# Routed experts in blocks of 256 rows in place of 512 rows

**Profiler page.** The page is one execution under the profiler, slowest core; times in us unless marked ns, Lnnn a source line. Parts: engine busy times, 40 slices in busy tenths (PEclk is TensorE's granted clock), DMA queues, the critical chain, the costliest instruction groups (busy, mean ns, idle before and its releaser), DMA issues.

```text
span 1595.6 us, 38790 instructions
## 1 busy us (share of the span) xinstructions
PE 1344.6 (84%) x10935; PEld 1105.9 (69%) x10935; DVE 1159.9 (73%) x3456; ACT 811.3 (51%) x2045; POOL 919.1 (58%) x1425
## 2 busy tenths in 40 slices
PE   7998888888888888888888888888853878878787
PEld 5777777777777767777776777677642666767676
DVE  8888888888878878888888888887753434433387
ACT  5665555555555555556555555555521434433332
POOL 3465656566555666666665556655552555555555
PEclk9999999999999999999999999989975999988988
DMA  8951112221112112113221111112222444444155
GB/s 232 181 89 42 41 42 49 54 49 40 40 40 40 43 43 40 40 43 64 46 40 40 40 40 45 42 40 41 41 44 77 124 131 126 128 129 121 45 162 148
DMA packets 150450, 114.21 MB, mean 72 GB/s; under 512 B 10484, under 2 KB 138663, under 8 KB 150400
## 3 DMA queue, kind: packets, MB, share of 16 engines
q1 hardware_dynamic: 141312, 96.68, 26.7%
q0 software_dynamic: 9088, 16.94, 3.2%
HBM read 50.13 MB, written 61.08 MB: 70 GB/s over the span
## 4 chain that ended last, share of the span: by engine, by line
PE 35%; DVE 21%; issue 21%; POOL 10%; SPq 7%; DMA 2%; ACT 1%; POOLq 1%; DVEq 1%; another core or an unknown queue 1%
PE head_banks L1356 8%; PE bank L1367 5%; PE bank L1377 4%; DVE pairs L1018 4%; POOL rows_dram L526 4%; DVE pairs L1022 4%; PE bank L1283 3%; PE bank L1284 3%; PE bank L1285 3%; DVE A L1043 3%; SPq L376 2%; DVE pairs L1027 1%; POOL token_rows L507 1%; PE head_banks L1540 1%; DVE xn L865 1%
## 5 line engine op out<-in xcount | busy, mean ns | idle before, releaser
L1018 DVE TENSOR_TENSOR_SCAN pairs<-pairs 128x128 f32<-128x128 f32 x512 | 252.9, 534 | 57.6 <-issue 40.1
L455 POOL TENSOR_SCALAR_AFFINE_SELECT A<-A 128x256 f32<-128x256 f32 x256 | 109.2, 427 | 260.2 <-ACT A L725 260.2
L1283 PE MATMUL bank<-h_hi,big 128*128 128x256 f32 x768 | 245.4, 319 | 3.2 <-DVE h_lo L873 2.9
L623 POOL DMA_INDIRECT y_dram<-pairs,y_row x156 | 157.4, 1009 | 136.3 <-issue 114.8
L1367 PE MATMUL bank<-A,shared 128*64 128x256 f32 (+1 forms) x2048 | 235.3, 353 | 0.0
L1356 PE MATMUL head_banks<-pairs 64*128 64x128 f32 x2048 | 232.0, 304 | 1.6 <-ACT kx L688 1.3
L1022 DVE TENSOR_TENSOR_SCAN pairs<-pairs,cap 128x128 f32<-128x128 f32 x512 | 221.9, 473 | 0.0
L1284 PE MATMUL bank<-h_lo,big 128*128 128x256 f32 x768 | 221.2, 288 | 0.0
L1285 PE MATMUL bank<-h_hi,big 128*128 128x256 f32 x768 | 220.9, 288 | 0.0
L725 ACT ACTIVATE A<-head_banks 128x384 f32<-128x384 f32 x256 | 125.3, 489 | 177.0 <-PE head_banks L1356 177.0
L533 POOL TENSOR_SCALAR pairs<-pairs 128x256 f32<-128x256 f32 x256 | 113.7, 444 | 145.0 <-ACT pairs L662 140.5
(11 more groups left out here) (195 smaller groups left out, 2898.6 us busy)
## 6 DMA issues: line engine op xcount, KB each, us to landing
rows_dram<-pad_row SPq DMA_DIRECT2D x68, 520.0 KB, 7.3
pairs<-rows_dram SPq DMA_DIRECT2D x39, 260.0 KB
pairs<-y_dram SPq DMA_DIRECT2D x16, 512.0 KB, 3.9
pairs<-in_L_ffn_gate_w_dram SPq DMA_DIRECT2D x39, 128.0 KB
pairs<-in_L_ffn_up_w_dram SPq DMA_DIRECT2D x39, 128.0 KB
pairs<-in_L_ffn_down_w_dram SPq DMA_DIRECT2D x39, 128.0 KB
mod_rows<-mod_rows_dram SPq DMA_DIRECT2D x32, 128.0 KB, 3.1
h_all<-h_tile SPq DMA_DIRECT2D x32, 128.0 KB, 2.0
```

Source lines behind the costliest of these rows:

```text
L623: g.indirect_dma_start(y_dram, bass.IndirectOffsetOnAxis(ap=y_row[:, u, n:n + 1], axis=0), y_out[:, u, n, :], None, bounds_check=TOKENS * ...
L1018: v.tensor_tensor_scan(F[:, par, cols], ga_t[:, par, cols], ga_t[:, par, cols], 1.0, ALU.mult, ALU.min)
L1283: t.matmul(dst, hi, m_hi, start=True, stop=False)
```

**Starting point.**

| | before |
|---|---|
| time, median of 3 runs | 1600.1 us (1592.74 to 1603.04) |
| the profiled execution: its time / its span | 1597.42 / 1595.6 us |
| TensorE busy (matmul) | 1344.6 us, 84% of the span |
| VectorE busy | 1159.9 us, 73% |
| ScalarE busy | 811.3 us, 51% |
| GpSimd busy | 919.1 us, 58% |
| transfers | 114.21 MB, mean 72 GB/s |
| granted TensorE clock, mean | 0.933 |

**Task.**

```python
shared = einsum(silu(x @ shared_gate.T) * (x @ shared_up.T), shared_down)
scores, indices = top_k(sigmoid(x @ router_w.T + routing_bias), 2)
w[token, indices] = scores / sum(scores)           # 8192 x 8, two entries in each row
g = silu(einsum('th,ehi->tei', xf, gate_w))        # 8 experts, h = 128, i = 256
u = einsum('th,ehi->tei', xf, up_w)
combined = einsum('tei,eih,te->th', g * u, down_w, w)
out = x + gb * (shared + combined)
```

**Patch.** The block size of the routed experts, until now the same constant as the step of the shared expert (512), becomes a constant of its own, 256. The number of blocks, the padding, the table and every loop bound follow from it; the widths of the block's tiles and the number of transposes, down matmuls and scatters per block are halved. The order of instructions on each engine stays the same, and so does the shared expert.

```diff
 TOKENS = B * T
-BLOCKS = TOP * TOKENS // STEP + E - 1
-REGION = TOKENS + STEP
+BLOCK = 256
+BT = BLOCK // P
+BLOCKS = TOP * TOKENS // BLOCK + E - 1
+REGION = TOKENS + BLOCK
 SPARE = E * REGION
-ROWS = SPARE + (E - 1) * STEP
+ROWS = SPARE + (E - 1) * BLOCK
 ROW = D + 2
 ...
         ed_in = pairs[:, 1024:1536].rearrange("p (u i d) -> p u i d", u=2, i=IT)
-        erows = pairs[:, 1536:2576].rearrange("p (u n c) -> p u n c", u=2, n=ST)
-        y_out = pairs[:, 2576:3600].rearrange("p (u n d) -> p u n d", u=2, n=ST)
+        erows = pairs[:, 1536:1536 + 2 * BT * ROW].rearrange("p (u n c) -> p u n c", u=2, n=BT)
+        y_out = pairs[:, 2576:2576 + 2 * BT * D].rearrange("p (u n d) -> p u n d", u=2, n=BT)
         y_in = pairs[:, 0:2048].rearrange("p (u n k d) -> p u n k d", u=2, n=ST, k=TOP)
 ...
         past = shared[:, 0:BLOCKS * E].rearrange("p (i e) -> p i e", e=E)
-        past_blocks = shared[:, 512:512 + BLOCKS * E].rearrange("p (i e) -> p i e", e=E)
-        filled = shared[:, 1024:1024 + E * (REGION // STEP)].rearrange("p (e m) -> p e m", e=E)
+        past_blocks = shared[:, 1024:1024 + BLOCKS * E].rearrange("p (i e) -> p i e", e=E)
+        filled = shared[:, 2048:2048 + E * (REGION // BLOCK)].rearrange("p (e m) -> p e m", e=E)
 
 ...
             pad_rows(1)
-            for n in range(ST):
+            for n in range(BT):
                 end = regions[:, TOKENS + n * P:TOKENS + (n + 1) * P, :].rearrange("e p c -> p e c")
 ...
                     alone(s_yr, i - 1)
-                row = sp.value_load(block_i[0:1, 0, ds(i, 1)], min_val=0, max_val=ROWS - STEP)
-                sp.dma_start(erows[:, u, :, :], rows_dram[ds(row, STEP), :].rearrange("(p n) c -> p n c", p=P)).then_inc(s_rin[u], 16)
+                row = sp.value_load(block_i[0:1, 0, ds(i, 1)], min_val=0, max_val=ROWS - BLOCK)
+                sp.dma_start(erows[:, u, :, :], rows_dram[ds(row, BLOCK), :].rearrange("(p n) c -> p n c", p=P)).then_inc(s_rin[u], 16)
 
 ...
                 alone(s_id, v + 1)
-                for n in range(ST):
+                for n in range(BT):
                     g.indirect_dma_start(y_dram, bass.IndirectOffsetOnAxis(ap=y_row[:, u, n:n + 1], axis=0),
 ...
                     sc.wait_ge(s_u, v * 2 - 2)
-                a.activation(eh_hi[:, u, :], HX[u][:, :], ACT.Copy).then_inc(s_ehh, 1)
+                a.activation(eh_hi[:, u, 0:BLOCK], HX[u][:, 0:BLOCK], ACT.Copy).then_inc(s_ehh, 1)
 
 ...
 
-            def silus(v):
+            def silus(v, width=STEP):
                 for i in range(IT):
                     sc.wait_ge(s_g, v * 2 + i + 1)
-                    a.activation(silu[:, i, :], GU[i][0][:, :], ACT.Silu).then_inc(s_silu, 1)
+                    a.activation(silu[:, i, 0:width], GU[i][0][:, 0:width], ACT.Silu).then_inc(s_silu, 1)
 
 ...
                 if not (isinstance(k, int) and k == 0):
-                    sc.wait_ge(s_ysc[u], k * 64)
-                a.activation(y_out[:, u, :, :], DN[u][:, :].rearrange("p (n d) -> p n d", n=ST), ACT.Copy).then_inc(s_yo, 1)
+                    sc.wait_ge(s_ysc[u], k * 16 * BT)
+                a.activation(y_out[:, u, :, :], DN[u][:, 0:BT * D].rearrange("p (n d) -> p n d", n=BT), ACT.Copy).then_inc(s_yo, 1)
 
 ...
             high_h(1, 1, 0)
-            silus(0)
+            silus(0, BLOCK)
 
 ...
                 high_h(k * 2 + 2, 0, k + 1)
-                silus(k * 2 + 1)
+                silus(k * 2 + 1, BLOCK)
                 copy_y_out(k * 2, 0, k)
 ...
                 high_h(k * 2 + 3, 1, k + 1)
-                silus(k * 2 + 2)
+                silus(k * 2 + 2, BLOCK)
                 copy_y_out(k * 2 + 1, 1, k)
 ...
 
-            def low_h(m, u, source):
+            def low_h(m, u, source, width=STEP):
                 alone(s_ehh, m + 1)
-                v.tensor_tensor(eh_lo[:, u, :], source, eh_hi[:, u, :].bitcast(f32), ALU.subtract).then_inc(s_ehl, 1)
-
-            def gate_times_up(m, u):
+                v.tensor_tensor(eh_lo[:, u, 0:width], source, eh_hi[:, u, 0:width].bitcast(f32), ALU.subtract).then_inc(s_ehl, 1)
+
+            def gate_times_up(m, u, width=STEP):
                 for i in range(IT):
 ...
                     alone(s_u, m * 2 + i + 1)
-                    v.tensor_tensor(act[:, u, i, :], GU[i][1][:, :], silu[:, i, :], ALU.mult).then_inc(s_act, 1)
+                    v.tensor_tensor(act[:, u, i, 0:width], GU[i][1][:, 0:width], silu[:, i, 0:width], ALU.mult).then_inc(s_act, 1)
 
 ...
                     pe.wait_ge(s_ehl, v - 1)
-                for n in range(ST):
+                for n in range(BT):
                     last = transpose(HX[u][:, n * P:(n + 1) * P], erows[:, u, n, 0:D], P)
 ...
 
-            def gate_up(v, u, w_hi_of, w_lo_of):
+            def gate_up(v, u, w_hi_of, w_lo_of, width):
                 for i in range(IT):
 ...
                     for m, signal in ((0, s_g), (1, s_u)):
-                        three_passes(GU[i][m][:, :], w_hi_of[:, m, cols], w_lo_of[:, m, cols],
-                                     eh_hi[:, u, :], eh_lo[:, u, :]).then_inc(signal, 1)
+                        three_passes(GU[i][m][:, 0:width], w_hi_of[:, m, cols], w_lo_of[:, m, cols],
+                                     eh_hi[:, u, 0:width], eh_lo[:, u, 0:width]).then_inc(signal, 1)
 
 ...
                 pe.wait_ge(s_ewl, v + 1)
-                gate_up(v, u, ew_hi[:, u, :, :], ew_lo[:, u, :, :])
+                gate_up(v, u, ew_hi[:, u, :, :], ew_lo[:, u, :, :], BLOCK)
 
 ...
                 pe.wait_ge(s_ehl, v + 1)
-                gate_up(v, u, gu_hi, gu_lo)
-
-            def down_project(v, u, weights):
+                gate_up(v, u, gu_hi, gu_lo, STEP)
+
+            def down_project(v, u, weights, tiles):
                 pe.wait_ge(s_act, v * 2 + 2)
-                for n in range(ST):
+                for n in range(tiles):
                     for i in range(IT):
 ...
                     pe.wait_ge(s_yo, v - 1)
-                down_project(v, u, ed_in[:, u, :, :])
+                down_project(v, u, ed_in[:, u, :, :], BT)
 
 ...
                     pe.wait_ge(s_comb, j - 1)
-                down_project(BLOCKS + j, u, down)
+                down_project(BLOCKS + j, u, down, ST)
 
 ...
             rows_transposed(1, 1, 0)
 
 ...
```

More of the change, by code:

```diff
@@ L101, in block_kernel @@
         block_no = sb("block_no", [P, BLOCKS])
-        block_rows = sb("block_rows", [P, REGION // STEP])
+        block_rows = sb("block_rows", [P, REGION // BLOCK])
         wts = sb("wts", [P, TILES, TOP])
@@ L162, in block_kernel @@
         dest = sb("dest", [P, 2, TOP * CHUNKS], i32)
-        y_known = sb("y_known", [P, 2, ST])
-        y_row = sb("y_row", [P, 2, ST], i32)
+        y_known = sb("y_known", [P, 2, BT])
+        y_row = sb("y_row", [P, 2, BT], i32)
         held = sb("held", [P, E])
@@ L349, in _ @@
                 sp.dma_start(xs[:, :, :], x_tiles).then_inc(s_xr, 16)
-                sp.wait_ge(s_pads, 16 * (ST + 1))
+                sp.wait_ge(s_pads, 16 * (BT + 1))
                 sp.wait_ge(s_fill, B * 32)
@@ L414, in _ @@
             load_down(BLOCKS - 1, 0)
-            sp.wait_ge(s_ysc[0], 64 * (BLOCKS // 2 + 1))
-            sp.wait_ge(s_ysc[1], 64 * (BLOCKS // 2))
+            sp.wait_ge(s_ysc[0], 16 * BT * (BLOCKS // 2 + 1))
+            sp.wait_ge(s_ysc[1], 16 * BT * (BLOCKS // 2))
             sp.wait_ge(s_dn, BLOCKS)
@@ L476, in _ @@
             counted(block_no[:, :], [[1, BLOCKS]], 0, 0).then_inc(s_const, 1)
-            counted(block_rows[:, :], [[STEP, REGION // STEP]], 0, 0).then_inc(s_const, 1)
+            counted(block_rows[:, :], [[BLOCK, REGION // BLOCK]], 0, 0).then_inc(s_const, 1)
             pool.wait_ge(s_pool, 8)
@@ L814, in _ @@
             high_h(BLOCKS - 1, 0, BLOCKS // 2)
-            silus(BLOCKS - 2)
+            silus(BLOCKS - 2, BLOCK)
             copy_y_out(BLOCKS - 3, 0, BLOCKS // 2 - 1)
@@ L818, in _ @@
             high_h_shared(0, BLOCKS, 1)
-            silus(BLOCKS - 1)
+            silus(BLOCKS - 1, BLOCK)
             copy_y_out(BLOCKS - 2, 1, BLOCKS // 2 - 1)
@@ L1155, in _ @@
             count(1)
-            BM = REGION // STEP
+            BM = REGION // BLOCK
             v.tensor_tensor(filled, rows_of(held[:, :].rearrange("p (e a) -> p e a", a=1), [P, E, BM]),
@@ L1174, in _ @@
             count(8)
-            v.tensor_scalar(block_at[:, :], block_at[:, :], float(STEP), None, ALU.mult).then_inc(s_tab, 1)
+            v.tensor_scalar(block_at[:, :], block_at[:, :], float(BLOCK), None, ALU.mult).then_inc(s_tab, 1)
             count(9)
@@ L1205, in y_rows_out @@
                 if not (isinstance(k, int) and k == 0):
-                    alone(s_ysc[u], k * 64)
+                    alone(s_ysc[u], k * 16 * BT)
                 v.tensor_copy(y_row[:, u, :], y_known[:, u, :]).then_inc(s_id, 1)
@@ L1230, in split_block @@
                 low_weights_of(m, u)
-                low_h(m, u, HX[u][:, :])
+                low_h(m, u, HX[u][:, 0:BLOCK], BLOCK)
```

(10 more changed lines are left out.)

**Estimate beforehand.** SyncE's queue was taken to bound the routed stage: 71 blocks at 5.6 us (4.4 undisturbed, 1.2 slow steps) make 398 us against 290 before, so 1600 + 108 gives about 1708 us, 8 times in 10 between 1645 and 1770.

**Outcome.** The kernel now needs 4.0% more time.

| | before | blocks of 256 rows |
|---|---|---|
| time, median | 1598.27 us (10 runs, 1592.74 to 1603.04) | 1661.43 us (9 runs, 1657.57 to 1663.79) |
| ratio to before, 95% interval | | 1.0395 [1.0376, 1.0414] |
| span of the profiled execution | 1595.6 us | 1664.6 us |
| row loads of the routed blocks, first to last start | 1221.7 to 1483.0 us | 1220.8 to 1564.7 us |
| per block (38 and 70 intervals) | 6.87 us | 4.91 us |

The kernel is slower by 3.95%, some 63 us by the medians; the two profiled executions differ by 69.0 us. In these the routed stage, from the first row load to the last, is 343.9 - 261.3 = 82.6 us longer. Behind it 12.7 us come back: the last scatter started 28.2 us after the last row load before (at 1511.2 us) and 15.4 us after it now (at 1580.1 us). With 0.9 us in front of the stage that gives the 69.0 us.

What follows compares the result with a forecast made beforehand.

Steps and rivals of the forecast that it cites:

- the forecast of slower: Whole kernel: slower at about 1708 us, chance 0.91; 0.04 within 1%, 0.05 faster.
- what paces the stage: Routed experts: SyncE's register loads, waits and transfer issues set the pace, 4.4 us per block undisturbed, whatever the block's rows.
- the undisturbed turn: SyncE's steps for one routed block without slow steps: 4.4 us, from turns of 3.95 and 4.83 us.
- first term: Routed stage before: 245 / 33 = 7.4 us per block, about 290 us for 39 blocks.
- second term: SyncE's slow steps in the routed stage: they stay, 1.2 us per block against 3 us before, giving 5.6 us per block.
- two reasons: SyncE's slow steps: they stay as weights per us rise, but shrink as a block moves fewer bytes of rows and results.
- third term: Rest of the kernel outside the routed stage: no change added to the 108 us.
- the stated range: Whole kernel's time: 8 times in 10 between 1645 and 1770 us.
- way to the other side: Routed stage: GpSimd's scatters set the pace, 71 x 3.5 = 249 us against 274, kernel about 1575 us; faster at 0.05.

**Why the forecast of slower held, and its size did not.**

**The main cause.** With blocks of 256 rows the routed stage goes at the pace of SyncE's instructions, and a turn of these does not shrink with the block. SyncE reads the block's row, reads the expert's number twice, tests several semaphores and issues four transfers: 27 instructions, and 29 with the end of the loop, whether a block has 512 rows or 256. The third turn of the stage, still ahead of the loop and nearly undisturbed, took 4.0 us in both kernels. Between the first and the last row load 70 turns at 4.91 us took 83 us more than 38 at 6.87 us; 13 us come back behind the stage. That makes the 69 us between the two profiled executions; by the medians the kernel takes 1661 us in place of 1598. Shown by taking steps out of SyncE's program and nothing else: with the two reads of the expert's number and their address arithmetic left out, the kernel with 71 blocks took 1593 us, 61 to 69 us less, and a block 3.93 us. Moving half the bytes of weights with as many instructions changed nothing (1662.55 us), though the traffic fell from 132 to 91 GB/s.

The loss could have been larger. As an estimate from these runs, with 4.45 us for an undisturbed turn, 32 more turns cost 142 us; what lies above that, SyncE's long steps and a few waits, fell from 38 x 2.42 = 92 us to 70 x 0.46 = 32 us, since a smaller block has fewer of the steps that come with scatters.

**Right: what paces the stage.** The prediction took SyncE's queue to be the limit from the chain of waits, in which its short steps follow each other without a long wait, and put the undisturbed turn at 4.4 us. After the change most turns took 4.1 to 5.9 us, and with one scatter per block, where hardly a long step is left, 4.3 us, or 4.6 us with the end of the loop. So the 4.4 us held, though one of the two turns that it was averaged from was misread: the 3.95 us began at 1394.95 us, behind the read of the row's number (which started at 1394.64 us), and left out the end of the loop, so they were not a complete turn. TensorE's shorter matmuls (351 ns in place of 473) and GpSimd's shorter scatter time (its idle time before the scatters rose from 136.3 to 224.0 us) gained nothing, as forecast.

**Wrong in size, first term: the block of before.** The prediction divided a window of 245 us by the 33 row loads in it and got 7.4 us per block, 290 us in all. But the last row load started at 1483.0 us and the window ran to 1500. From first to last load a block took 6.87 us, and 39 of them 268 us. This error made the stage of before 22 us too long and so hid part of the loss.

**Wrong in size, second term: the slow steps that stay.** It said that the steps of about 0.7 us would stay with 1.2 us per block, as the weights per us rise, and arrived at 5.6 us per block and +108 us. Measured were 4.91 us and +63; above the turn of 4.4 us stood 0.5 us per block and not 1.2. Such steps fell from 4.6 to 1.0 per block (between 1240 and 1480 us, steps of over 0.6 us). They do not follow the bytes of the weights: with half of these they were as many (1.1). They follow the scatters: one per block in place of two, with SyncE's program unchanged, left 0.2 per block, and the block fell from 4.91 to 4.48 us. The change halves the scatters of a block, and this is the part of the block's price that did shrink. Of the prediction's two reasons the one for the steps to stay, more weights per us, is refuted; the one for them to shrink, fewer bytes of rows and results, fits as far as the results go, as leaving out scatters takes away both their number and their bytes.

**Wrong in size, third term: behind the stage.** The prediction put the rest of the kernel at no change. From the last row load to the end it took 99.9 us in place of 112.6, 13 us less.

**Luck in the number.** The measured 1661 us lie inside the stated range, 47 us below the 1708. The errors partly cancelled: with the right 268 us for the stage of before the same sum, its other terms as they stood, would have given +130 us and about 1730 us.

**The strongest objection.** The prediction's way to the other side was that GpSimd's scatters set the pace of the large blocks, with about 1575 us as the outcome. It was wrong on the outcome, and half right on the kernel before: with the reads of the expert's number left out of the 512-row kernel the gain was 18 to 20 us and not the 47 that they cost on SyncE, since at 6.42 us per block VectorE and ScalarE already waited, by their rows and the kernel's lines, for the scatters to land; and with one scatter per block in place of four that kernel took 1529 us, 74 less, and a block 5.33 us, with SyncE waiting for TensorE. So two chains lay within 0.45 us of each other in a block of 512 rows. The change cut the one of the scatters, which was just below the limit, and multiplied the one of SyncE, which was the limit.

**Still open.** What a step of 0.7 us is. They come with scatters, and in the 512-row kernel they also became rare (8 in place of 129) when SyncE got fewer instructions and real waits. No run here tells whether the scatters' instructions, their descriptors or their packets delay SyncE.

The Trainium skill, page "Perfetto Trace Analysis", section "What "DMA-bound" means", counts the sequencer of the issuing engine among the three limits of a DMA-bound kernel and expects its track to be solid with DMA slices. The trace agrees on the limit and not on the picture: of a turn of 4.1 us the four transfer issues fill 0.33 + 0.33 + 0.38 + 0.38 = 1.4 us, and the rest is register loads, tests of semaphores and the loop, which are not counted as busy.

**What to carry to other kernels.**

Before a block is made smaller, price the turn of the engine that issues its transfers: everything that happens once per block, the reads of addresses and the semaphore tests included. Here it was some 4.4 us, more than half of the 6.9 us that a block of twice the size took, so that halving the block could only lose. A wait for a transfer says that it landed late; whether it was long or issued late is told by the issuing engine's own waits. Here these were empty, and fewer instructions helped where fewer bytes did not. Measure a stage's pace from the first to the last issue of one line, not by counting within a window that runs past its end.

**What the runs showed of the hardware.**

- A register check of SyncE behind the read of the expert's number, 18 ns in the median, took up to 721 ns in the stage with four scatters per block, and at most 168 ns with two; with one, all were 18 ns. Other instructions of SyncE still took up to 716 ns with two.
- The issue of one transfer cost SyncE 0.33 to 0.38 us in the median, whether it moved 128 or 64 KB of weights (0.332 us for 130 KB of rows); reading one number from SBUF into its registers cost 0.27 us, and about 0.6 us with the steps around it.
- With the steps undisturbed, 130 KB of rows landed 2.0 to 2.1 us after the start of their issue, as the view of the row load's line has it for 256-row blocks with one scatter (for 35 of the 71 loads, the ones whose landing the trace holds):

```profile
DMA to landing us min/median/max: 2.0/2.0/2.1
```
